# Far masks of a two-layer graph attention kernel: 13 of 16 units a pass by an adding DMA, 3 by XOR

### What is the reference?

```python
h = (x @ W).reshape(N, H, D)                  # N = 4096, H = 4, D = 32
si = jnp.einsum('nhd,d->nh', h, a1)
sj = jnp.einsum('nhd,d->nh', h, a2)
e = si[:, :, None] + sj.T[None, :, :]
e = jnp.where(e > 0, e, ALPHA * e)            # ALPHA = 0.2
e = jnp.where(adj[:, None, :] > 0, e, NEG_INF)
attn = jax.nn.softmax(e, axis=-1)
out = jnp.einsum('nhm,mhd->nhd', attn, h).reshape(N, H * D)
```

### What was edited?

The near unit itself becomes the far unit: after its near matmuls, 13 of 16 units a pass are turned by a DMA that GpSimd issues and that adds the adjacency to the unit in place (512 KB, `accum_op`), and the last three (13, 14, 15) by XOR in place on VectorE. `ONE` goes from 56 to 64, so that a mask byte is 0x40. One ring of eight units takes the place of the rings of five and three. The taken units, their wide matmuls and their negated values are gone. VectorE makes the second comparison of nine units a pass instead of six. TensorE runs the near matmuls of unit `step` and then the far ones of unit `step - 3`; at the start of a pass, units 0 and 1 run near together, then 2, then 3 and far 0, and so on; units 14 and 15 run far together at its end.

```diff
-    ONE = 56
+    ONE = 64
...
-        RING, FAR_RING = 5, 3
+        RING = 8
...
-        DVE_PAIRS = (2, 3, 4, 5, 6, 7)
-        DVE_CMPS = len(DVE_PAIRS)
+        DVE_UNITS = (3, 5, 7, 9, 10, 11, 12, 13, 15)
+        DVE_CMPS = len(DVE_UNITS)
+        LAG = 3
+        FLIPPED = (13, 14, 15)
...
+            for u in added:
+                h, g, n = u // (2 * NU), u // NU % 2, u % NU
+                pool.wait_ge(q_used, u + 3)
+                pool.dma_start(unit_u16[u % RING], adj_word[:, n, g * HALF:(g + 1) * HALF],
+                               accum_op=ALU.add).then_inc(rest_in[u % RING], 16)
...
                 if u >= RING:
-                    act.wait_ge(q_used, u - RING + 3)
-                    if not taken(u - RING):
-                        act.wait_ge(rest_made, fars_until(u - RING) + 2)
+                    act.wait_ge(rest_used, u - RING + 3)
...
-            def keep_far(h, g, jj, k):
-
-                u = h * (2 * NU) + g * NU + jj * 2 + k
-                if taken(u):
+            def flip_far(h, g, n):
+
+                u = (2 * h + g) * NU + n
+                if n not in FLIPPED:
                     return
-                dve.wait_ge(q_made, u + 3)
-                if far_place[u] >= FAR_RING:
-                    dve.wait_ge(rest_used, far_order[far_place[u] - FAR_RING] + 3)
-                nc.vector.tensor_tensor(far_u32[far_slot(u)], near_u32[u % RING], adjacency(g, jj, k), ALU.bitwise_xor)\
-                    .then_inc(rest_made, 1)
+                dve.wait_ge(q_used, u + 3)
+                nc.vector.tensor_tensor(unit_u32[u % RING], unit_u32[u % RING], adjacency(g, n // 2, n % 2),
+                                        ALU.bitwise_xor).then_inc(rest_made, 1)
...
+            def far_ready(u):
+
+                if u in flipped:
+                    pe.wait_ge(rest_made, flipped.index(u) + 1)
                 else:
+                    pe.wait_ge(rest_in[u % RING], 16 * times_added(u))
...
             for h in range(HEADS):
                 for g in range(2):
+                    for step in range(1, NU + LAG - 1):
+                        if g == 0 and step < NU and (step % 2 == 0 or step == 1):
+                            pe.wait_ge(v1_made, h * NCH + step // 2 + 1)
+                        if step == 1:
+                            near_first(h, g)
+                        elif step < NU:
+                            near_unit(h, g, step // 2, step % 2)
+                        if LAG <= step < NU + LAG - 2:
+                            far_unit(h, g, (step - LAG) // 2, (step - LAG) % 2)
+                    far_last(h, g)
```

More of the change, by code:

```diff
@@ L112, in gnn_two_layers @@
         PAIRS = NT // 2
-        TAKEN_PAIRS = (2, 4, 6)
         CH = 4
         NCH = NB // CH
-        GROUPS = 2 * NB + 2 * len(TAKEN_PAIRS)
-        group_at = [c * 2 * CH + 2 * len([jj for jj in TAKEN_PAIRS if jj < c]) for c in range(NCH)]
+        GROUPS = 2 * NB
         v1 = part(arena_b, 0, [GROUPS, 3, C1], bf16)
@@ L125, in gnn_two_layers @@
         at_b = v1_bytes + res_bytes
[L126 to L132, removed]
+        units += [arena_b[:, at_b + n * 4096:at_b + (n + 1) * 4096] for n in range(RING - 6)]
+        unit_i8 = [v.bitcast(i8).rearrange("p (i b) -> p i b", b=2) for v in units]
+        unit_u16 = [v.bitcast(u16) for v in units]
+        unit_u32 = [v.bitcast(u32) for v in units]
+        unit_f8 = [v.bitcast(f8).rearrange("p (i b) -> p i b", b=2) for v in units]
         arena_d = sb("arena_d", [P, 2 * E0 * 4], u8)
@@ L266, in gnn_two_layers @@
         rest_made = sem("rest_made")
+        rest_in = [sem(f"rest_in{n}") for n in range(RING)]
         q_used = sem("q_used")
@@ L275, in gnn_two_layers @@
         v1_mid = sem("v1_mid")
-        v1_taken = sem("v1_taken")
         fin_steps = sem("fin_steps")
@@ L296, in gnn_two_layers @@
         DVE_Q = (1, 2, 3)
-        DVE_PAIRS = (2, 3, 4, 5, 6, 7)
-        DVE_CMPS = len(DVE_PAIRS)
+        DVE_UNITS = (3, 5, 7, 9, 10, 11, 12, 13, 15)
+        DVE_CMPS = len(DVE_UNITS)
+        LAG = 3
+        FLIPPED = (13, 14, 15)
         FIN_STEPS = 7
-        FARS = NU - len(TAKEN_PAIRS)
         OG = 4
@@ L345, in gnn_two_layers, with times_added @@
                 V1_STARTS[(2 * h - 1) * PAIRS + 3 + c] = (h, c)
[L347 to L357, removed]
+        added = [u for u in range(HEADS * 2 * NU) if u % NU not in FLIPPED]
+        flipped = [u for u in range(HEADS * 2 * NU) if u % NU in FLIPPED]
+        def times_added(u):
+            return len([v for v in added if v <= u and v % RING == u % RING])
         def v1_chunk(h, c):
@@ L362, in v1_chunk @@
             prod4 = prods[(h * NCH + c) % PRODS]
-            dst = v1[:, group_at[c]:group_at[c] + 2 * CH]
+            dst = v1[:, c * 2 * CH:(c + 1) * 2 * CH]
             return prod4, prod4.rearrange("p j b c -> p (j b) c"), dst, js
@@ L388, in v1_low @@
             nc.vector.tensor_tensor(dst[:, :, 2, :], prod, dst[:, :, 1, :], ALU.subtract).then_inc(v1_made, 1)
[L389 to L393, removed]
         def v1_high(act, h, c):
@@ L680, in compare_unit @@
                 if u >= RING:
-                    act.wait_ge(q_used, u - RING + 3)
-                    if not taken(u - RING):
-                        act.wait_ge(rest_made, fars_until(u - RING) + 2)
-                both = k == 0 or jj not in DVE_PAIRS
-                for p in range(2 if both else 1):
+                    act.wait_ge(rest_used, u - RING + 3)
+                if u == 6:
+                    for n in range(2):
+                        act.wait_ge(x1_stored[n], 16 * (NT // 2))
+                for p in range(1 if 2 * jj + k in DVE_UNITS else 2):
                     last = nc.scalar.activation(
-                        near_i8[u % RING][:, :, p], srow[g], ACT.Sign, scale=-1.0,
+                        unit_i8[u % RING][:, :, p], srow[g], ACT.Sign, scale=-1.0,
                         bias=nsj[:, h, jj * 4 + 2 * k + p:jj * 4 + 2 * k + p + 1])
@@ L986, in _ @@
             nc.vector.tensor_scalar(nsj[:, :, :], sj, -1.0, None, ALU.mult).then_inc(q_made, 2)
-            nc.vector.memset(small[:, 15:16], 0.0).then_inc(rest_made, 2)
             dve.wait_ge(q_made, 2)
@@ L1019, in adjacency, with compare_second @@
                 return adj_u32[:, jj * 2 + k, g * (HALF // 2):(g + 1) * (HALF // 2)]
-            def compare_last(h, g, jj):
-                u = h * (2 * NU) + g * NU + jj * 2 + 1
+            def compare_second(h, g, jj, k):
+                u = h * (2 * NU) + g * NU + jj * 2 + k
                 if u >= RING:
[L1024 to L1027, removed]
+                    dve.wait_ge(rest_used, u - RING + 3)
+                j = jj * 4 + 2 * k + 1
+                nc.vector.tensor_scalar(unit_i8[u % RING][:, :, 1], srow[g], nsj[:, h, j:j + 1],
                                         float(ONE), ALU.is_gt, ALU.mult).then_inc(cmp_dve, 1)
@@ L1033, in keep_near @@
                 dve.wait_ge(cmp_act, u + 1)
-                if k == 1 and jj in DVE_PAIRS:
-                    dve.wait_ge(cmp_dve, (2 * h + g) * DVE_CMPS + DVE_PAIRS.index(jj) + 1)
-                nc.vector.tensor_tensor(near_u32[u % RING], near_u32[u % RING], adjacency(g, jj, k),
+                if 2 * jj + k in DVE_UNITS:
+                    dve.wait_ge(cmp_dve, (2 * h + g) * DVE_CMPS + DVE_UNITS.index(2 * jj + k) + 1)
+                nc.vector.tensor_tensor(unit_u32[u % RING], unit_u32[u % RING], adjacency(g, jj, k),
                                         ALU.bitwise_and).then_inc(q_made, 1)
-            def keep_far(h, g, jj, k):
-                u = h * (2 * NU) + g * NU + jj * 2 + k
-                if taken(u):
+            def flip_far(h, g, n):
+                u = (2 * h + g) * NU + n
+                if n not in FLIPPED:
                     return
-                dve.wait_ge(q_made, u + 3)
-                if far_place[u] >= FAR_RING:
-                    dve.wait_ge(rest_used, far_order[far_place[u] - FAR_RING] + 3)
-                nc.vector.tensor_tensor(far_u32[far_slot(u)], near_u32[u % RING], adjacency(g, jj, k), ALU.bitwise_xor)\
-                    .then_inc(rest_made, 1)
+                dve.wait_ge(q_used, u + 3)
+                nc.vector.tensor_tensor(unit_u32[u % RING], unit_u32[u % RING], adjacency(g, n // 2, n % 2),
+                                        ALU.bitwise_xor).then_inc(rest_made, 1)
             def sums(h, g):
@@ L1129, in pair @@
                     dve.wait_ge(srow_in[g], h * 16 + 16)
-                if jj in DVE_PAIRS:
-                    compare_last(h, g, jj)
+                if at == 3:
+                    for n in range(2):
+                        dve.wait_ge(x1_stored[n], 16 * (NT // 2))
+                for k in range(2):
+                    if 2 * jj + k in DVE_UNITS:
+                        compare_second(h, g, jj, k)
                 keep_near(h, g, jj, 0)
+                if before and jj == 0:
+                    flip_far(*before, NU - 2)
                 if before and jj == 1:
```

(80 more changed lines are left out.)

### Where does the old version spend its time?

The page is one execution under the profiler, slowest core; times in us unless marked ns, Lnnn a source line. Parts: engine busy times, 40 slices in busy tenths (PEclk is TensorE's granted clock), DMA queues, the critical chain, the costliest instruction groups (busy, mean ns, idle before and its releaser), DMA issues.

```text
span 738.3 us, 23040 instructions
## 1 busy us (share of the span) xinstructions
PE 646.6 (88%) x9998; PEld 565.0 (77%) x9998; DVE 609.2 (83%) x1096; ACT 562.1 (76%) x503; POOL 42.4 (6%) x62
## 2 busy tenths in 40 slices
PE   0899999999999826999998999998999998999950
PEld 0775666666666516999998899998899998899950
DVE  5894666646556356998999999999999999999988
ACT  1783555554554268999999999999999999999631
POOL 0000000000000100000000000000000000030064
PEclk9999999999999956999999999999999999999995
DMA  7873999999894210010010010010010010020022
GB/s 242 324 266 115 360 351 366 370 360 365 315 364 193 73 66 2 3 60 3 2 59 3 2 59 3 3 59 2 3 60 3 3 59 3 3 67 2 4 74 99
DMA packets 20962, 87.99 MB, mean 119 GB/s; under 512 B 2305, under 2 KB 11393, under 8 KB 11393
## 3 DMA queue, kind: packets, MB, share of 16 engines
q1 hardware_dynamic: 20000, 86.19, 30.9%
q10 hardware_dynamic: 864, 0.36, 0.2%
HBM read 82.28 MB, written 4.26 MB: 117 GB/s over the span
## 4 chain that ended last, share of the span: by engine, by line
PE 55%; DVE 32%; issue 7%; ACT 4%; DMA 1%; SPq 0%; DVEq 0%; ACTq 0%
PE ps L1403 26%; PE ps L1313 23%; DVE arena_a L1036 6%; DVE arena_b L1047 4%; DVE arena_b L1059 4%; DVE arena_a L1027 4%; PE ps L1271 3%; PE ps L1255 2%; ACT arena_a L686 2%; DVE arena_a L1047 2%; DMA arena_b<-in_x_dram 1%; DVE arena_b L1082 1%; DVE arena_b L1077 1%; DVE cent_hT L1175 1%; DVE hx L1107 1%
## 5 line engine op out<-in xcount | busy, mean ns | idle before, releaser
L686 ACT ACTIVATE arena_a<-arena_a,nsj 128x2048 int8<-128x2048 f32 x208 | 398.5, 1995 | 6.2 <-DVE arena_a L1047 2.7
L1403 PE MATMUL ps<-arena_b,arena_a 128*128 128x99 bf16 (+1 forms) x5216 | 289.6, 215 | 30.2 <-DVE arena_a L1036 26.8
L1403 PEld LDWEIGHTS ps<-arena_b,arena_a 128*128 128x128 fp8e4 x5216 | 274.5, 98 | 34.9 <-issue 22.2
L1313 PE MATMUL ps<-arena_b,adjT 128*128 128x388 bf16 x1024 | 174.4, 327 | 1.5 <-DVE arena_b L836 1.5
L1036 DVE TENSOR_TENSOR arena_a<-arena_a,adjT 128x1024 uint32<-128x1024 uint32 x128 | 152.8, 1219 | 13.7 <-ACT arena_a L686 13.7
L1313 PEld LDWEIGHTS ps<-arena_b,adjT 128*128 128x128 fp8e4 x1024 | 99.0, 97 | 67.8 <-issue 1.8
L572 ACT ACTIVATE adjT<-ps 128x1024 uint16<-128x1024 uint16 x64 | 62.3, 1019 | 78.6 <-PE ps L1271 78.3
L1403 PE MATMUL ps<-arena_b 128*128 128x99 bf16 x2208 | 117.2, 208 | 4.9 <-DVE arena_b L1047 4.7
L1403 PEld LDWEIGHTS ps<-arena_b 128*128 128x128 fp8e4 x2208 | 106.8, 98 | 6.4 <-DVE arena_b L1047 6.2
L782 DVE TENSOR_SCALAR arena_a<-arena_a 128x2048 fp8e4<-128x2048 int32 x48 | 58.5, 1220 | 31.5 <-DMA arena_a<-in_adj_dram 29.7
L1047 DVE TENSOR_TENSOR arena_b<-arena_a,adjT 128x1024 uint32<-128x1024 uint32 x69 | 83.9, 1220 | 0.0
(11 more groups left out here) (160 smaller groups left out, 414.9 us busy)
## 6 DMA issues: line engine op xcount, KB each, us to landing
arena_a<-in_adj_dram SPq DMA_DIRECT2D x64, 1024.0 KB, 6.8
arena_a<-si_rows SPq DMA_DIRECT2D x8, 1024.0 KB, 4.6
arena_b<-in_x_dram SPq DMA_DIRECT2D x4, 512.0 KB, 7.4
arena_b<-in_x_dram SPq DMA_DIRECT2D x16, 128.0 KB, 5.0
x_rows<-arena_b SPq DMA_DIRECT2D x16, 128.0 KB, 2.7
arena_a<-x_rows SPq DMA_DIRECT2D x2, 1024.0 KB, 5.3
out_dram<-arena_a SPq DMA_DIRECT2D x8, 256.0 KB, 2.1
arena_b<-in_L_gnn_w_att_dram ACTq DMA_DIRECT2D x1, 128.0 KB, 5.6
```

What stands on the lines that cost most here:

```text
L686: last = nc.scalar.activation(near_i8[u % RING][:, :, p], srow[g], ACT.Sign, scale=-1.0, bias=nsj[:, h, jj * 4 + 2 * k + p:jj * 4 + 2 * k ...
L1313: last = nc.tensor.matmul(ps_l0[s % 2][B % 2], adj_f8[:, J // 2, B * P:(B + 1) * P, J % 2], v0[:, J, :], start=(J == 0), stop=(J == NB - 1))
L1403: return nc.tensor.matmul(to, stationary, moving, start=first, stop=final, skip_group_check=True)
```

### How long did it take before?

| | |
|---|---|
| time, median of 3 runs | 742.05 us (739.9 to 742.11) |
| the profiled execution's own time | 740.17 us |
| its span in the profile | 738.3 us |
| busy share of the span: TensorE | 88% |
| VectorE | 83% |
| ScalarE | 76% |
| GpSimd | 6% |
| mean granted TensorE clock | 0.964 |

### What happened to the run time?

The edit hardly moved the run time (-0.34%).

| | before | after |
|---|---|---|
| time, median of 20 runs each | 740.73 us (739.9 to 742.11) | 738.53 us (734.75 to 748.99) |
| ratio to before | | 0.9966, 95% interval 0.9951 to 0.998 |
| the profiled execution's own time | 740.17 us | 735.05 us |
| its span in the profile | 738.3 us | 733.3 us |
| mean granted TensorE clock | 0.964 | 0.953 |

The kernel is faster by 2.2 us, a third of a per cent; 24 us were forecast. The runs also scatter more than those of before.

A forecast was written before the change was run, and what follows sets the result against it. ScalarE's 55.3 us was taken as the pass before; afterwards ScalarE and TensorE, level near 49 us, plus start-of-pass stalls give about 52 us instead of 55. Eight times 3 us saves 24: 742 becomes 718 us, between 693 and 760.

The forecast's parts named there:

- That ScalarE, VectorE and TensorE all get room: Attention stage, layer two: per pass ScalarE falls from 55.3 to 49.3 us, VectorE loses 8 us, TensorE is near 49 us.
- VectorE stops mattering: Each attention pass: VectorE loses ten of 13 XORs and gains three comparisons, 8 us less, so it no longer limits.
- That transfers stall TensorE only at the start of a pass, by 2 to 3 us: Unit 0's far matmuls come 3.1 us after its near ones; an add lands in 5 to 6 us, stalling TensorE.
- The way to the other side: 13 transfers a pass, 4.5 us each in series, need 58.5 us; time near 770 us; chance of slower 0.30.
- The sum for the pass: Attention stage: a pass of about 52 us instead of 55 saves 3 us, times eight passes 24 us.
- The pass of the kernel before: ScalarE before: 26 comparisons of 1.995 us, 51.9 us, plus casts, 55.3 us a pass; eight passes about 440 us.
- TensorE's new work: TensorE per pass: narrow matmuls replace 96 wide ones; 1,024 narrow ones at about 48 ns are about 49 us.

### Why was the prediction wrong: the gain was there, and a load that the change had not touched took it back?

The prediction was 718 us against 742; measured were 738.5 against 740.7, faster by 0.34%. The main cause: with the change 13 adds of 512 KB a pass run on the DMA engines, and the 1,024 KB load of score rows for a later pass (in pass 7 a load of the first layer's output, of the same size), whose issue was left where it was, falls among the last of them. Delaying these loads until the adds of the pass were done, with nothing else changed, took the kernel to 717.7 us; the same delay of the score rows in the kernel before changed nothing (ratio 0.9997). So about 21 of the 23 us that the change then gives were lost to that one overlap.

1. **That ScalarE, VectorE and TensorE all get room: right.** In windows of 50 us all three were idle for 3 to 7 us after the change. That ScalarE has to go from 26 comparisons a pass to 23 was shown too: with the load delayed, the kernel with 26 took 736.9 us, 19.2 us more than with 23. That VectorE stops mattering was wrong at the start of a pass, where TensorE still waits for its masks (step 4).

2. **That transfers stall TensorE only at the start of a pass, by 2 to 3 us: the step that failed.** The prediction counted each add by itself, against the matmuls between the near and the far use of its unit: 3.1 us at the start of a pass, about 10 in mid-pass (9.2 by its own 48 ns a matmul). The size was nearly right: the median add landed after 6 to 6.6 us, 5 to 6 were estimated. What was not counted is the queue: an add holds all 16 DMA engines for 2.81 us and one comes every 2.84 us in mid-pass, where the adds kept these engines busy for 99.3% of a stretch of 19 us, so there was no slack in which anything else could be moved. The load fell among the last three adds of the pass; the add for unit 12 landed after 10.19 us in the pass that was looked at. In each pass but the last TensorE stopped 0.4 to 2.0 us for that add, and 0.2 to 1.9 us more in the middle of the unit before, for "issue" (time in which it waited for nothing that the profile shows). Together these stops are 16.2 us, worked out from the starts of matmuls; with the load delayed none of them is left, and the attention stage of the trace is 18.9 us shorter (408.1 us instead of 427.0). Put into mid-pass, the load cost nearly the same: 734.7 us, with a median landing of 8.0 us and gaps before the far matmuls of units 8 and 9. The Trainium skill states in "DMA: Bandwidth & Descriptors", under "Issuing engines are not separate DMA queues", that transfers which the scalar, sync and GpSimd engines start end up on the same 16 DMA engines and interleave. The traces agree: the load, which SyncE starts, takes 4.6 us in the kernel before, 7.8 beside the adds that GpSimd starts, and 4.8 again once it is delayed.

3. **The way to the other side, 13 adds of 4.5 us each that can't keep up: wrong in that form.** No row of before gave the 4.5 us; 2.81 us were measured. By themselves the adds keep up in mid-pass; they have no room for a megabyte more. With adds of an eighth of the rows the kernel took 710.5 us, 28 us less than the change as made. Delaying the load alone gave 21 of these; the other 7 fit the waits for the first adds of a pass, about 2 us in every second pass.

4. **The sum for the pass: several sizes off, in opposite directions.** The pass of the kernel before was put at 55 us, from 26 comparisons at their mean duration of 1.995 us and a stage of about 440 us. Neighbouring comparisons overlap in the records: 208 are busy for 398.5 us, 1.92 each; the passes measured 53.5 us on average, the stage 432. TensorE's new work was put at 49 us, from 48 ns a matmul; 512 in a row took 23.03 us, 45 ns each, and a pass without gaps took 45.4. Against that, the gaps were 6.2 us a pass in place of the 3 to 4 that were counted. So the predicted new pass of 52 us met the measured 52.5, and its gain over the old one, 3 us, was 1.1. With the load delayed the gaps were 3.7 us and the new pass 49.7 us, 3.8 less than the old one. Even there the parts differ from the sum: adds held TensorE for about 2 us in every second pass, where 2 to 3 us in every pass were counted, and VectorE's masks and values for 1.6 to 4.7 us in each of passes 2 to 7, where about 1 us was allowed for the reductions. That this run came out at the predicted 718 us is in part luck.

5. **Two limits at one height hide each other.** With 26 comparisons a pass on ScalarE the kernel took 736.7 us with the early load and 736.9 with the delayed one; with 23 it took 738.5 and 717.7. Looked at one at a time, either would have been called free.

What stays open is how TensorE came to stop for "issue" in the middle of a unit (6.5 us in all by the profile). The trace points to its instructions: the profile lists 16 KB packets of an instruction queue among the DMA queues (79 over the span), and each of the seven stops of the change ended 1.0 to 1.5 us after such a packet had come in, one that had started 8.3 to 10.2 us after the one before it, while the next followed after 3.3 to 4.4 us. So the instructions very probably came late over the same full DMA engines; no run changed that alone. The stops were gone with the load delayed and with adds of an eighth. The load isn't always needed for them, though: with the load delayed and the far matmuls four steps behind the near ones, seven stops of 0.3 to 1.1 us came back in mid-pass, each 1.2 to 1.6 us behind such a packet.

The gaps of 3 to 4 us at the start of each pass also stay. With the load delayed, XORs for the first two units together with earlier masks took 723.2 us, and a longer step between near and far 730.3 us, both slower than the 717.7 us without; each moved the wait to something else.

### What carries over to other kernels?

When a change puts a steady stream of transfers on the DMA engines, work out the share that it takes where it is densest, not over the span, and then go through every other transfer of that stage, those left unchanged first: ask when each is issued and what is in flight then. A load that is needed a whole pass later belongs in the stretch in which the stream rests. And where two engines were level before, take both limits away before judging either.

### What did the runs show of the hardware?

- An add of 512 KB from SBUF into SBUF, issued by GpSimd, holds the 16 DMA engines for 2.81 us (39.8% of 733.3 us for 104) and lands after 6.0 to 6.6 us in a stream of one every 2.84 us. One of 64 KB holds them for 0.59 us (8.6% of 708.5 us for 104), a fifth of the time for an eighth of the bytes, and lands after 2.7 us. Issuing one shows as about 1 us on GpSimd (90.0 us for 88 of them).
- VectorE showed no loss from the adds in the SBUF beside it: 56 of its comparisons took 1,291 ns on average and the other 16 took 1,244, against 1,271 before, and with adds of an eighth the 56 took 1,289; its masks took 1,218 ns, before 1,219.
- TensorE's granted clock was 1.00 (2.4 GHz) in every window from 340 to 690 us before the change, and 0.95 to 1.00 after it. In the trace of the change it fell to 0.5 (1.2 GHz) four times between 340 and 700 us, for 3.4 us each, at 498, 539, 644 and 696 us; each time TensorE had resumed less than 1 us before from a gap of 1.9 to 4.5 us. Other gaps of 2.6 us were not followed by a fall. The matmuls of the pass with two such stretches took 48.7 us without gaps and those of a pass with one 47.0, where others took 45.4. With the load delayed there were still three such stretches, so this is not the main cause.
